# Order of work in the last attention slots: the inverse deviation ahead of the scaling on GpSimd, the exponentials ahead of the third normalisation and the weight casts on ScalarE

## The chip, the cores and the metric

The kernel runs on one core of a Trainium2 chip. The metric is the device time of one execution in microseconds, as the median of several runs. A profile of one execution, taken by the hardware profiler, stands beside it.

## What is computed

One decoder block over 8 batches of 128 tokens with 512 features. Each of the three sublayers reads a layer norm of the residual x and adds to x.

```python
x = x + attn(layernorm(x))      # gelu(x @ ((w1^T w2^T) * sparse_mask) + b2)
x = x + xattn(layernorm(x), ctx)  # 32 query heads, 8 key/value heads of 128, rope, softmax, @ wo
x = x + ffn(layernorm(x))       # silu(x W1) * (x W3), then W2; each W is a tiled 1/4 plus a rank-2 term
```

## The kernel before, in words

All matrix products are made of fp32 numbers that are split in a high part (a cast to fp32r, on ScalarE) and a low part (the difference, on VectorE or GpSimd), and three products of these are summed; the lines L258, L259 and L260 are these three for every product. Each engine has a program of its own, and the programs meet by counting semaphores. Every engine works through its program strictly in the order written, so the order is written by hand.

The cross attention runs in slots n = 0 to 65. A slot is one batch with one key/value head (HG = 4 query heads), 64 pairs in all (SLOTS = 64); the work of a pair is spread over three slots. Slots 2 to 49 are a hardware loop, slots 50 to 65 are written out (tail_slots). With TAIL = 58, the last slots, 59 to 65, also prepare the feed-forward stage: the third layer norm, its transposes and the splitting of the feed-forward weights. In slot n of these last ones:

- TensorE computes the scores of n (L515), transposes the probabilities of n-1 (L526), projects the output of n-2 with wo (L258 to L260, out<-in `ps<-wo_h,o_h`), transposes a normalised batch (transpose_c, L502, from slot 60 on, batches 0 to 4), and multiplies probabilities n-1 with the values (`ps<-pT_h,vo_h`). Behind slot 64's stands lora_in(0) (L568). After slot 65 come the feed-forward tiles up(0), up(1), transpose_c(5), up(2), up(3), transpose_c(6) and so on.
- ScalarE copies the attention output of n-2 as its high part (o_h, L782), copies the transposed batch n-61 (split_c, L734), normalises batch n-60 (norm_c: shift L739, then the normalisation L746), casts the transposed probabilities of n-1 (split_p, L754), casts a part of the feed-forward weights (weights_hi: g1 in slot 60, g3 in 61, bg in 62, bu in 63, bd and g2 in 64; L760 to L773), and computes the four exponentials of n (L794). In slot 60 the weight cast stands behind the exponentials. norm_c(6) and norm_c(7) stand behind silu(0) and silu(1) of the feed-forward stage, after the load of the Silu table.
- VectorE makes o_l of n-2 (L1036, as soon as o_h is there), adds the mask and takes the maximum of n (L1053), corrects the cast of the probabilities of n-1 (pT_l, L1024), takes the statistics of batch n-59 (norm_stats, L904 to L910, which ends in vep), the reciprocal of the sums of the exponentials (L1072), the sum of split_c (L1031) and the addition to x (L1082).
- GpSimd scales the exponentials of n by the reciprocals (L1247, which counts normd), computes the inverse deviation of batch n-59 as vep to the power -0.5 (inverse_c, L1263, which counts powd), and computes low parts of weights: g1 in slot 61, g3 in 62 (L1284), bg in 63, bu in 64 (stack_lo, L1269).

What meets here: the transposes of n-1 wait for normd of n-1; the projection of n-2 waits for o_l; norm_c(b) waits for inverse_c(b), and from batch 2 on for transpose_c(b-2), since xn3 has two buffers; the copy o_h of n-2 waits for the product with the values, and everything behind it on ScalarE waits with it.

Of the kernel before, what the change touches and what calls it, by code (L numbers as in the profile page):

```python
# [22 lines left out]
B, S, D = 8, 128, 512  # L23
# [14 lines left out]
SLOTS = KV * B  # L38
# [49 lines left out]
def decoder_block(nc, stream, x, mask, consts, spmask, b2, w1q, w3q, w2q, a_cols, bg_rows, bu_rows,  # L88
                  a2_cols, b2_rows, out):
    with ExitStack() as ctx:  # L90
        def sem(name):
            return ctx.enter_context(nc.semaphore(name))

        def sb(scope, name, shape, dt=F32):
# [132 lines left out]
        agg, vepd, powd, xnd = sem("agg"), sem("vepd"), sem("powd"), sem("xnd")  # L227
# [7 lines left out]
        scored, masked, expd, recd, normd = (sem("scored"), sem("masked"), sem("expd"), sem("recd"),  # L235
                                             sem("normd"))
# [29 lines left out]
        def at(value, per_turn, turn):  # L266

            return value if turn is None else turn * per_turn + value
# [30 lines left out]
        def makes_values(n):  # L299

            return n < SLOTS and n // B % 2 == 0
# [22 lines left out]
        TAIL = SLOTS - B + 2  # L324
# [344 lines left out]
        def _(act):  # L669
# [17 lines left out]
            def load_table(function):  # L687

                act.activation(table_out[:, table_col[function]:table_col[function] + 1], minus_half[:, 0:1],
                               function)  # L690
# [39 lines left out]
            def split_c(b):  # L730
                act.wait_ge(t3, b + 1)
                if b >= 4:
                    act.wait_ge(umm, 1)
                act.copy(xc[:, :, (b % 4) * S:(b % 4 + 1) * S],  # L734
                         ps[:, t3_bank[b], :].rearrange("p (k t) -> p k t", k=KC)).then_inc(t3_out, 1)

            def norm_c(b):
                act.wait_ge(powd, B // 2 + B + 1 + b)
                act.activation(shift[:, b:b + 1], nmean[:, b:b + 1], ACT.Copy, scale=rstd[:, 2, b:b + 1])\  # L739
                   .then_inc(shifted, 1)  # L740
                act.wait_ge(shifted, b + 1)
                if b >= 2:
                    act.wait_ge(t3, b - 1)
                elif b == 0:
                    act.wait_ge(tile_mm, TE * 2 * KV)
                act.activation(xn3[:, b % 2, :], xres[:, b, :], ACT.Identity, bias=shift[:, b:b + 1],  # L746
                               scale=rstd[:, 2, b:b + 1]).then_inc(xnd, 1)

            def split_p(m, turn):

                act.wait_ge(pT, at(m + 1, BODY, turn))
                if m >= 1:
                    act.wait_ge(pv, at(m, BODY, turn))
                act.copy(pT_h[:], ps[:, 4, :]).then_inc(pT_hid, 1)  # L754

            def weights_hi(n):

                if n == TAIL + 2:
                    act.wait_ge(in_ff[0], 3 * 16)
                    act.copy(g1_h[:], g1_raw[:]).then_inc(g_hi, 1)  # L760
                if n == TAIL + 3:
                    act.copy(g3_h[:], g3_raw[:]).then_inc(g_hi, 1)
                if n == TAIL + 4:
                    act.wait_ge(in_ff[1], 2 * 16)
                    act.copy(bg_s[:], bg_raw[:]).then_inc(bs_hi, 1)
                if n == TAIL + 5:
                    act.copy(bu_s[:], bu_raw[:]).then_inc(bs_hi, 1)
                if n == SLOTS:
                    act.wait_ge(womm, SLOTS - B)
                    act.wait_ge(in_ff[2], 3 * 16)  # L770
                    act.copy(bd_s[:], bd_raw[:]).then_inc(bd_hi, 1)
                    act.copy(g2_h[:, 0:FT - 1, :], g2_raw[:, 0:FT - 1, :])
                    act.copy(g2_h[0:FQ - (FT - 1) * P, FT - 1, :], g2_raw[0:FQ - (FT - 1) * P, FT - 1, :])\  # L773
                       .then_inc(g2_hi, 1)

            def slot(n, turn=None):
                if n >= 2:
                    m = n - 2
                    act.wait_ge(pv, at(m + 1, BODY, turn))
                    if m >= 1:  # L780
                        act.wait_ge(womm, at(m, BODY, turn))
                    act.copy(o_h[:], ps[:, 5, :]).then_inc(o_hid, 1)  # L782
                if TAIL + 3 <= n <= SLOTS:
                    split_c(n - TAIL - 3)
                if n >= TAIL + 2:
                    norm_c(n - TAIL - 2)
                if 1 <= n <= SLOTS:
                    split_p(n - 1, turn)
                if n >= TAIL + 3:
                    weights_hi(n)  # L790
                if n < SLOTS:
                    act.wait_ge(masked, at(n + 1, BODY, turn))
                    for h in range(HG):
                        last = act.activation(pr[:, n % 2, h, :], pr[:, n % 2, h, :], ACT.Exp,  # L794
                                              bias=nmx[:, n % 2, h:h + 1], scale=-1.0,
                                              accum_out=rs[:, n % 2, h:h + 1])
                    last.then_inc(expd, 1)
                if n == TAIL + 2:
                    weights_hi(n)
                for c in chunks_of(n):  # L800
                    chunk(c, turn)
                if makes_values(n):
                    act.wait_ge(vmm, at(value_count(n), VPT, turn))
                    if n >= 2:
                        act.wait_ge(pv, at(n - 1, BODY, turn))
                    act.copy(values_of(n)[0], ps[:, 7, 0:P])
                    act.copy(values_of(n + B)[0], ps[:, 7, P:2 * P]).then_inc(v_hid, 1)
# [57 lines left out]
                slot(n)  # L865
            split_sum(0)
            split_c(4)
            load_table(ACT.Silu)
            act.wait_ge(in_ff[3], 16)
            for i in range(2 * UPS):  # L870
                silu(i)
                if i < 2:
                    norm_c(6 + i)
                if not alone(i):
                    weigh(i)
                if i == UPS:
                    take_lora(0)
                if i == 1:
                    split_c(5)
                if i == 3:  # L880
                    split_c(6)
                if i == 5:
                    split_c(7)
                if i == 7:
                    split_sum(1)
                if i == UPS + 4:
                    split_v(0)
                if i == UPS + 5:
                    split_gs(1, 0)
                elif i % 4 == 0 and i and i != UPS + 4:  # L890
                    split_gs((i // 4 - 1) // FT, (i // 4 - 1) % FT)
# [307 lines left out]
        def _(pool):  # L1199
# [43 lines left out]
            def slot(n, turn=None):  # L1243
                if n < SLOTS:

                    pool.wait_ge(recd, at(n + 1, BODY, turn))
                    pool.tensor_tensor(pr[:, n % 2], pr[:, n % 2],  # L1247
                                       rc[:, n % 2, :].rearrange("p (h a) -> p h a", a=1)
                                       .to_broadcast([P, HG, P]), ALU.mult).then_inc(normd, 1)
                for c in chunks_of(n):  # L1250
                    chunk(c, turn)
                for t in tiles_of(n):
                    add_rope(t, turn)
# [7 lines left out]
            def inverse_c(b):  # L1261
                pool.wait_ge(vepd, 2 * B + b + 1)
                pool.tensor_tensor(rstd[:, 2, b:b + 1], vep[:, 2, b:b + 1], minus_half[:, 0:1], ALU.pow)\  # L1263
                    .then_inc(powd, 1)
# [6 lines left out]
                pool.wait_ge(done, 1)  # L1271

            for n in tail_slots:
                slot(n)
                if n >= TAIL + 1:
                    inverse_c(n - TAIL - 1)
                if TAIL + 3 <= n <= TAIL + 4:

                    i = n - TAIL - 3
                    hi, lo, raw = ((g1_h, g1_l, g1_raw), (g3_h, g3_l, g3_raw))[i]  # L1280
                    pool.wait_ge(g_hi, i + 1)
                    for piece in range(2):
                        cols = slice(piece * FF // 2, (piece + 1) * FF // 2)
                        pool.tensor_tensor(lo[:, cols], raw[:, cols], f(hi[:, cols]), ALU.subtract)\  # L1284
                            .then_inc(g_lo, 1)
                if n == TAIL + 5:
                    pool.wait_ge(powd, B // 2 + B + n - TAIL)
                    stack_lo(bg_s, bg_raw, bs_hi, 1, bg_lod)
                if n == SLOTS:
                    pool.wait_ge(powd, B // 2 + B + n - TAIL)  # L1290
                    stack_lo(bu_s, bu_raw, bs_hi, 2, bu_lod)
# [110 lines left out]
```

## Time and profile before

| | us |
|---|---|
| median of three runs | 725.23 (725.17 to 725.58) |
| profiled execution as a whole | 726.06 |
| its span, first to last instruction | 723.9 |

| engine | busy, us | share of the span |
|---|---|---|
| TensorE matmuls (PE) | 703.9 | 97% |
| TensorE weight loads (PEld) | 585.3 | 81% |
| VectorE (DVE) | 489.6 | 68% |
| ScalarE (ACT) | 308.6 | 43% |
| GpSimd (POOL) | 353.4 | 49% |

The shares are averages over stages. The slots 59 to 65 lie between 602 and 644 us of the span; in that stretch ScalarE is far busier than its average. In the timelines, "start, us, engine, line, operation, out<-in, count" is followed by the engine's idle time before the instruction and what ended it.

### The profile page before, as it was taken

How to read it: one execution, taken by the hardware profiler on the slowest of the kernel's cores; microseconds unless marked ns; L12 is line 12 of the kernel's file. 1: busy time of each engine (PE TensorE's matmuls, PEld its weight loads, DVE VectorE, ACT ScalarE, POOL GpSimd, SP SyncE). 2: the span in 40 equal slices, each digit the busy share in tenths (PEclk: the TensorE clock that was granted, in tenths of full speed). 3: DMA queues.
4: the chain of work that ended last, by engine and by line, in shares of the span. 5: the costliest groups of instructions: out<-in, count | busy, mean ns of one | idle time of the engine just before them, and what ended most of it. 6: DMA issues, size and time to landing. Idle time of an engine off the chain costs nothing. (4 is left out here: it accounts for less than half of the span.)

```text
span 723.9 us, 11822 instructions
## 1 busy us (share of the span) xinstructions
PE 703.9 (97%) x3634; PEld 585.3 (81%) x3634; DVE 489.6 (68%) x1293; ACT 308.6 (43%) x917; POOL 353.4 (49%) x300
## 2 busy tenths in 40 slices
PE   8799999999999999999999999999999999899997
PEld 6677888888888888888888888888888887676674
DVE  5877766666666566667656666676666567779865
ACT  5553234343534342434343434343444336875431
POOL 1698634353546243536452425464444243577633
PEclk9899999999999999999999999999999999999999
DMA  8533111111111100101120011121100006000011
GB/s 294 183 87 88 43 32 30 31 43 30 45 45 43 30 29 29 43 29 44 43 58 16 29 29 43 29 57 47 43 18 27 1 1 199 1 1 1 0 59 58
DMA packets 19630, 35.50 MB, mean 49 GB/s; under 512 B 2635, under 2 KB 3659, under 8 KB 19587
## 3 DMA queue, kind: packets, MB, share of 16 engines
q1 hardware_dynamic: 19587, 35.01, 15.9%
q8 instruction: 17, 0.28, 0.2%
q14 instruction: 26, 0.21, 0.1%
HBM read 32.91 MB, written 2.10 MB: 48 GB/s over the span
## 5 line engine op out<-in xcount | busy, mean ns | idle before, releaser
L1247 POOL TENSOR_TENSOR pr<-pr,rc 128x512 f32<-128x512 f32 x64 | 66.6, 1041 | 293.8 <-DVE rc L1072 293.8
L754 ACT CAST pT_h<-ps 128x512 fp32r<-128x512 f32 x64 | 37.5, 585 | 240.9 <-PE ps L526 240.9
L1024 DVE TENSOR_TENSOR pT_l<-ps,pT_h 128x512 fp32r<-128x512 f32 x64 | 44.3, 692 | 104.6 <-ACT pT_h L754 104.5
L258 PE MATMUL ps<-wo_h,o_h 128*128 128x512 f32 x256 | 106.5, 416 | 1.2 <-DVE o_l L1036 1.0
L1218 POOL TENSOR_TENSOR qr<-qr,rot 128x512 f32<-128x512 f32 x80 | 102.6, 1290 | 9.9 <-DVE rot L978 9.9
L258 PE MATMUL ps<-xT_h,wq_h 128*128 128x512 f32 x256 | 104.1, 407 | 0.8 <-DVE rot L978 0.7
L794 ACT ACTIVATE pr<-pr,nmx 128x128 f32<-128x128 f32 x256 | 99.7, 393 | 11.9 <-DVE nmx L1053 11.9
L260 PE MATMUL ps<-xT_h,wq_l 128*128 128x512 f32 x256 | 100.3, 392 | 0.0
L260 PE MATMUL ps<-wo_h,o_l 128*128 128x512 f32 x256 | 100.2, 391 | 0.0
L259 PE MATMUL ps<-wo_l,o_h 128*128 128x512 f32 x256 | 100.2, 391 | 0.0
L259 PE MATMUL ps<-xT_l,wq_h 128*128 128x512 f32 x256 | 99.7, 390 | 0.0
L515 PEld LDWEIGHTS ps<-qr 128*128 128x128 f32 x512 | 66.9, 191 | 5.2
L515 PE MATMUL ps<-qr 128*128 128x128 f32 x512 | 67.4, 274 | 0.0
L975 DVE TENSOR_TENSOR qr<-ps,cst 128x512 f32<-128x512 f32 x80 | 55.3, 691 | 14.1 <-PE ps L260 13.1
L1053 DVE CUSTOM_DVE_ANT_0 pr<-ps,maskq 128x128 f32<-128x128 f32 x256 | 58.5, 284 | 3.2 <-issue 3.2
L258 PEld LDWEIGHTS ps<-wo_h,o_h 128*128 128x128 f32 x256 | 48.2, 188 | 11.2 <-DVE o_l L1036 2.6
L260 PEld LDWEIGHTS ps<-wo_h,o_l 128*128 128x128 f32 x256 | 48.1, 188 | 11.0
L260 PEld LDWEIGHTS ps<-xT_h,wq_l 128*128 128x128 f32 x256 | 48.0, 188 | 10.4
L258 PEld LDWEIGHTS ps<-xT_h,wq_h 128*128 128x128 f32 x256 | 48.3, 189 | 10.0 <-issue 1.8
L977 DVE TENSOR_TENSOR rot<-ps,cst 64x512 f32<-64x512 f32 x80 | 55.4, 693 | 1.1
L978 DVE TENSOR_TENSOR rot<-ps,cst 64x512 f32<-64x512 f32 x80 | 54.7, 684 | 1.1
L259 PEld LDWEIGHTS ps<-wo_l,o_h 128*128 128x128 f32 x256 | 48.4, 189 | 8.3 <-issue 0.2
(156 smaller groups left out, 1516.2 us busy)
## 6 DMA issues: line engine op xcount, KB each, us to landing
stg<-in_stream SPq DMA_DIRECT2D x96, 256.0 KB, 2.6
xres<-in_x SPq DMA_DIRECT2D x8, 256.0 KB, 6.9
out<-ost SPq DMA_DIRECT2D x8, 256.0 KB, 2.1
spm<-in_spmask SPq DMA_DIRECT2D x1, 1024.0 KB, 7.8
g_raw<-in_w1q SPq DMA_DIRECT2D x1, 688.0 KB, 4.6
g_raw<-in_w3q SPq DMA_DIRECT2D x1, 688.0 KB, 6.3
bg_raw<-in_bg_rows SPq DMA_DIRECT2D x1, 516.0 KB, 7.8
bu_raw<-in_bu_rows SPq DMA_DIRECT2D x1, 516.0 KB, 9.2
```

Of the source, the lines that this page charges most:

```text
L258: pe.matmul(dst, a_hi, b_hi, start=first, stop=False)
L259: pe.matmul(dst, a_hi, b_lo, start=False, stop=False)
L260: return pe.matmul(dst, a_lo, b_hi, start=False, stop=last)
L515: mm = pe.matmul(scores[:, n % 2, h, :], qr[:, n // 4 % 2, 1 + h, cols], qr[:, n // 4 % 2, 0, cols], start=True, stop=True)
L794: last = act.activation(pr[:, n % 2, h, :], pr[:, n % 2, h, :], ACT.Exp, bias=nmx[:, n % 2, h:h + 1], scale=-1.0, accum_out=rs[:, n % 2, h ...
L975: dve.tensor_tensor(qr[:, half % 2, e, :].rearrange("p (b s) -> p b s", b=4), src, table(0, DK, cosT), ALU.mult)
L977: dve.tensor_tensor(dst[0:h], src[h:DK], table(h, DK, sinT), ALU.mult)
L978: dve.tensor_tensor(dst[h:DK], src[0:h], table(0, h, sinT), ALU.mult).then_inc(rope_mul, 1)
L1024: dve.tensor_tensor(pT_l[:], ps[:, 4, :], f(pT_h[:]), ALU.subtract).then_inc(pT_lod, 1)
L1053: last = dve.tensor_tensor_reduce(pr[:, n % 2, h, :], scores[:, n % 2, h, :], maskq[:, b, :], -1.0, HIGHEST, ALU.add, ALU.min, nmx[:, n % ...
L1218: pool.tensor_tensor(qr[:, half % 2, e, :], qr[:, half % 2, e, :], rot[:, t % 2, :], ALU.add)\
L1247: pool.tensor_tensor(pr[:, n % 2], pr[:, n % 2], rc[:, n % 2, :].rearrange("p (h a) -> p h a", a=1) .to_broadcast([P, HG, P]), ALU.mult).t ...
```

## The change

On ScalarE, in slots 59 to 64, the normalisation of batch n-59 (one batch, so one slot, earlier than before) and the weight cast stand behind the exponentials of n, where before the normalisation of batch n-60 and the cast stood ahead of them. norm_c(6) moves ahead of the table load, and norm_c(7) from behind silu(1) to behind silu(0). On GpSimd, the inverse deviation of a slot stands ahead of its scaling. One wait of GpSimd in slot 63 is counted by the scaling (normd) in place of the inverse deviation (powd). Nothing is computed differently.

```diff
@@ ScalarE, slot(n)
                 if TAIL + 3 <= n <= SLOTS:
                     split_c(n - TAIL - 3)
-                if n >= TAIL + 2:
-                    norm_c(n - TAIL - 2)
                 if 1 <= n <= SLOTS:
                     split_p(n - 1, turn)
-                if n >= TAIL + 3:
-                    weights_hi(n)
                 if n < SLOTS:
                     act.wait_ge(masked, at(n + 1, BODY, turn))
                     for h in range(HG):
...
                     last.then_inc(expd, 1)
-                if n == TAIL + 2:
+                if TAIL + 1 <= n <= SLOTS:
+                    norm_c(n - TAIL - 1)
+                if n >= TAIL + 2:
                     weights_hi(n)
@@ ScalarE, after the slots
             split_sum(0)
             split_c(4)
+            norm_c(6)
             load_table(ACT.Silu)
             act.wait_ge(in_ff[3], 16)
             for i in range(2 * UPS):
                 silu(i)
-                if i < 2:
-                    norm_c(6 + i)
+                if i == 0:
+                    norm_c(7)
                 if not alone(i):
                     weigh(i)
@@ GpSimd
             for n in tail_slots:
-                slot(n)
                 if n >= TAIL + 1:
                     inverse_c(n - TAIL - 1)
+                slot(n)
...
                 if n == TAIL + 5:
-                    pool.wait_ge(powd, B // 2 + B + n - TAIL)
+                    pool.wait_ge(normd, SLOTS)
                     stack_lo(bg_s, bg_raw, bs_hi, 1, bg_lod)
```

## Rows read from the trace of the kernel before

**Rows 1.** The page's first part: busy time (share of the span) and count by engine

```profile
PE 703.9 (97%) x3634; PEld 585.3 (81%) x3634; DVE 489.6 (68%) x1293; ACT 308.6 (43%) x917; POOL 353.4 (49%) x300
```

**Rows 2.** TensorE's waits: line <- releaser: us in all, times, longest

```profile
PE ps L258 <- DVE xT_l L929: 2.9, 1, 2.9
...
PE ps L526 <- POOL pr L1247: 2.3, 3, 1.4
```

**Rows 3.** Timeline of TensorE, slots 60 to 65: transposes, scores, last projection

```profile
608.47 1.05 PE L515 MATMUL ps<-qr 128*128 128x128 f32 x8
609.36 0.60 PE L526 MATMUL ps<-cst,pr 128*128 128x128 f32 x4
...
614.92 0.60 PE L526 MATMUL ps<-cst,pr 128*128 128x128 f32 x4
...
620.99 0.65 PE L526 MATMUL ps<-cst,pr 128*128 128x128 f32 x4 [0.31 <-POOL pr L1247]
...
627.27 0.66 PE L526 MATMUL ps<-cst,pr 128*128 128x128 f32 x4 [0.55 <-POOL pr L1247]
...
633.54 0.66 PE L526 MATMUL ps<-cst,pr 128*128 128x128 f32 x4 [1.42 <-POOL pr L1247]
...
641.23 0.79 PE L258 MATMUL ps<-wo_h,o_h 128*128 128x512 f32 x1
```

**Rows 4.** Timeline of ScalarE, slot 63 and the start of slot 64

```profile
625.86 0.58 ACT L782 CAST o_h<-ps 128x512 fp32r<-128x512 f32 x1
...
627.75 0.29 ACT L739 ACTIVATE shift<-nmean,rstd 128x1 f32<-128x1 f32 x1 [0.82 <-POOL rstd L1263]
628.08 0.82 ACT L746 ACTIVATE xn<-xres,shift,rstd 128x512 f32<-128x512 f32 x1
628.80 0.57 ACT L754 CAST pT_h<-ps 128x512 fp32r<-128x512 f32 x1
629.27 1.34 ACT L767 CAST bu_s<-bu_raw 96x1376 fp32r<-96x1376 f32 x1
630.51 0.40 ACT L794 ACTIVATE pr<-pr,nmx 128x128 f32<-128x128 f32 x1
...
632.16 0.58 ACT L782 CAST o_h<-ps 128x512 fp32r<-128x512 f32 x1
632.64 0.59 ACT L734 COPY xc<-ps 128x512 f32<-128x512 f32 x1
```

**Rows 5.** Timeline of GpSimd, slot 63: scaling, then inverse deviation

```profile
626.17 1.04 POOL L1247 TENSOR_TENSOR pr<-pr,rc 128x512 f32<-128x512 f32 x1 [1.45 <-DVE rc L1072]
627.17 0.55 POOL L1263 TENSOR_TENSOR rstd<-vep,cst 128x1 f32<-128x1 f32 x1
```

**Rows 6.** Timeline of VectorE, slot 59: o_l, first mask, statistics, variance

```profile
604.20 0.68 DVE L1036 TENSOR_TENSOR o_l<-ps,o_h 128x512 fp32r<-128x512 f32 x1
604.80 0.28 DVE L1053 CUSTOM_DVE_ANT_0 pr<-ps,maskq 128x128 f32<-128x128 f32 x1
...
606.24 0.68 DVE L904 BATCH_NORM_STATS2 stats<-xres 128x6 f32<-128x512 f32 x1
...
607.25 0.14 DVE L910 TENSOR_SCALAR vep<-mv 128x1 f32<-128x1 f32 x1
```

**Rows 7.** Timeline, all engines, 648 to 651 us: start of the feed-forward stage

```profile
648.11 0.60 PE L502 MATMUL ps<-cst,xn 128*128 128x128 f32 x4
648.31 0.60 ACT L822 ACTIVATE sil<-ps 128x512 f32<-128x512 f32 x1 [0.17 <-PE ps L592]
...
648.94 0.69 DVE L1111 TENSOR_TENSOR gate<-ps,sil 128x512 f32<-128x512 f32 x1 [1.04 <-ACT sil L822]
...
650.40 0.39 PE L258 MATMUL ps<-xs_h,g_h 128*128 128x512 f32 x1
```

**Rows 8.** Two windows: busy (count) by engine, PEclk, DMA share, GB/s

```profile
20.00:30.00 10.00, 7.40 (x24) 5.95 (x25) 7.75 (x17) 5.60 (x11) 5.83 (x5) 0.66 0.64 201
...
627.30:633.60 6.30, 4.88 (x24) 3.58 (x24) 4.50 (x18) 5.45 (x14) 4.84 (x5) 1.00 0.00 0
```

## Prediction

> **What bounds the kernel now.** I read the page's table of engines first: TensorE is busy for 97% of the span [rows 1], so the edit can only win what TensorE idles, and it costs what it makes TensorE idle in addition. Then TensorE's waits [rows 2]: three waits of L526, the transposes of the probabilities, for GpSimd's scaling come to 2.3 us. They are the only idle that this edit aims at. The timeline of TensorE places them: the transposes of slots 60 to 64 start at 609.36, 614.92, 620.99, 627.27 and 633.54 [rows 3]. From slot 60 to 61 nothing is waited for, so an undisturbed round of TensorE is 5.56 us. The next two rounds are 6.07 and 6.28. The last, 6.27, has no scores in it (the scores take 609.36 less 608.47 = 0.89), so its floor is 4.67. Over the floor stand 0.51 + 0.72 + 1.60 = 2.83 us. This is the most that perfect ordering of these slots can win.
>
> ScalarE's timeline shows why [rows 4]. In slot 63 it waits 0.82 for the inverse deviation (L1263), then does shift, normalisation, cast of pT, cast of a weight, and only then the exponentials, on which reciprocal, scaling and transposes wait. On GpSimd [rows 5] the inverse deviation stands behind the 1.00 of the scaling. So the exponentials do wait for other work. The question is what else ScalarE owes in a round, because it is nearly full: there the copy of the output sum (L782) starts at 632.16, one round of 6.30 us after 625.86.
>
> **The change, part by part.** No instruction is added or removed, no DMA moves and SP's queue is untouched; only orders on ScalarE and GpSimd change.
>
> (a) GpSimd: the inverse goes ahead of the scaling. It starts 1.00 us earlier in relation to the scaling, and the scaling is up to 0.51 later (626.17 to 627.17 and the inverse's 0.55 with its overlap) when the sums are ready at once. In slot 59, VectorE's variance ends at 607.25 + 0.14 = 607.39 [rows 6]. With 0.1 us to GpSimd (my estimate; the handovers in the rows are 0.03 to 0.06) the inverse runs 607.49 to 608.04, and the scaling, 1.04 long, from about 608.00 to 609.04. The transposes want it at 609.36 [rows 3], so some 0.3 us of cover is left and the price is nothing. Were the inverse slower by more than that cover, TensorE would pay the rest one for one. In slot 63 the correction of bg now waits for the last scaling (normd), which is the instruction right ahead of it on GpSimd; behind it are the sixth inverse and the correction of bu, and up(0) waits for both corrections. Scaling and inverse together are as long in either order, so I charge nothing; the cover is TensorE's slots 64 and 65.
>
> (b) ScalarE: exponentials ahead of normalisation and weight cast. The exponentials gain shift, normalisation and cast, 0.33 + 0.72 + 1.24 [rows 4], and the 0.82 of waiting. But the same work now stands between the exponentials and the next slot's output copy L782. Behind that copy are VectorE's o_l and TensorE's output projection, and, because VectorE does o_l ahead of the masks, the next scores' masks and exponentials too. I lay one round out, counted from the start of L782, with steps taken start to start:
> - copy ends 0.58 [rows 4]; o_l starts 0.62, handed over in 0.04;
> - o_l to masks 0.60 (604.20 to 604.80), masks to statistics 1.44 (604.80 to 606.24) [rows 6], so statistics start at 2.66 and, 1.15 later (606.24 to 607.39), the variance is there at 3.81;
> - the masks start at 1.22 and are over some 0.9 later (an estimate: within the 1.44 VectorE has the cast correction of pT besides), so the exponentials run 2.15 to 3.80 (1.65 from 630.51 to 632.16 [rows 4]). ScalarE meanwhile has only two copies of 0.48 and 0.47 to do, so it idles some 0.7 us for the masks;
> - inverse 3.91 to 4.46, with 0.1 of handover (the estimate of (a)) and 0.55 [rows 5]; shift 4.49 (GpSimd to ScalarE took 0.03: 627.17 + 0.55 to 627.75);
> - normalisation 4.82, cast 5.54, next L782 at 6.78.
> So ScalarE idles about 0.7 us twice in each round (for the masks, and for statistics plus inverse) and has 0.48 + 0.48 + 0.47 + 1.65 + 0.33 + 0.72 + 1.24 = 5.4 us of work. A round becomes 6.78 us, where it was 6.30 before and where TensorE's floor is 5.56.
>
> Now the position. In slot 59 the inverse ends at 608.04 by (a); shift 608.07, normalisation 608.40, L782 at 609.12, and 1.36 behind its start (worked out below) the projection at 610.48, where the transposes leave TensorE free at 609.36 + 0.66 = 610.02: 0.46 late. Slots 60 to 63 are four rounds: L782 of slot 64 starts at 609.12 + 4 x 6.78 = 636.24. The output projection follows 0.58 + 0.04 + 0.69 + 0.05 = 1.36 later, at 637.60. Before, it followed the transposes at 633.54 + 0.66 = 634.20. Difference: +3.40 us. The 2.83 of waits for the scaling are indeed gone in this sum, but new waits for o_l of about 1.2 us in slots 61 to 63 and of 2 in slot 64 (which has no scores) have taken their place. Behind 634.20 TensorE worked without a gap in the trace of before, so there is nothing to absorb it.
>
> (c) Slot 64 and 65. The sixth normalisation now stands in slot 64 ahead of the down weights' casts. The steps from L782 at 636.24 are: copies 0.96, pT's cast 0.57, handover 0.04, correction 0.60, statistics 1.15, inverse 0.65, shift and normalisation 0.03 + 1.05, and the casts of 2048 columns, 1.24 x 2048 / 1376 = 1.85 (an estimate from the cast of 1376). The last L782 starts at 643.1, and the last projection could start at 644.5. TensorE itself comes to it 641.23 - 634.20 = 7.03 after the one before [rows 3], at 644.6. I take nothing, but the cover is used up, and a further slip would be paid whole; I allow 0.5.
>
> (d) The last two normalisations. norm_c(6) goes ahead of the table load; it ends the load near sil(0)'s own time, which I count as nothing. norm_c(7) now follows sil(0), and it waits for transpose_c(5), which TensorE does only after up(1). Behind it stands sil(1). In old times: transpose_c(5) at 648.11 + 0.60 = 648.71, normalisation 0.72, so sil(1) at 649.47 instead of 648.31 [rows 7], 1.16 later. Its gate moves from 648.94 to 650.10, ends 650.79, and up(3), which started at 650.40, waits for it: +0.45. ScalarE and VectorE then enter the following tiles later than TensorE, so up(4) may wait again, bounded by 1.16 in all; I take 0.2 more. Bounds for (d): 0 to 1.16, value 0.65. VectorE slips along, so no later wait for a gate gives this back.
>
> **Sum.** 3.40 + 0.65 = +4.05 us. The profiled execution took 726.06 as a whole, 723.9 of it span, and would become 730.1. The median of the runs is 0.83 below that execution, so the forecast is 725.23 + 4.05 = 729.3.
>
> **A rule of the skill.** What the rows show first: after TensorE's longest wait, 2.9 us for xT_l [rows 2], the granted clock over 20 to 30 us was 0.66 of full speed [rows 8], a mixture of 1.2 and 2.4 GHz. The 1.42 us wait at 633.54 [rows 3] left the clock at 1.00 [rows 8]. The Trainium skill (TensorE: Matmul & The Clock Gate, Part 1) says that the gate follows how busy the array has recently been, so that idleness brings the half rate back. By that rule, my new waits, closer together than any of before, could bring it down; by the trace alone, up to 1.4 us of waiting, it stays at full and the sum stands.
>
> **The rivals.**
> 1. Faster, at 723.5 (722.8 to 723.8), chance 0.06. Place: the two idle stretches of ScalarE in its round. If scores and statistics are ready when it comes to them, its round is its 5.4 us of work, TensorE's 5.56 binds, and the edit wins 2.83 less 0.46 of the start and 0.65 of (d): 1.7 us. The point of decision is a round of (634.20 - 1.36 - 609.12) / 4 = 5.93 us: below it these slots win, above it they lose. For it speaks that ScalarE's sum of work is under TensorE's round; against it that o_l stands ahead of the masks on VectorE, and that all steps from L782 to the variance are in a chain whose rows I have.
> 2. No difference, 725.2, within 1.45 us, chance 0.07. Either the round comes out between 5.6 and 6.1 (5.93 plus or minus 1.45 / 4, less what (d) costs), with half of ScalarE's idleness not there, or the edit doesn't bring the exponentials forward, because another wait already holds them. Against the first stand the steps above; against the second, that the exponentials of slot 63 started right behind the cast [rows 4], with no wait of their own.
> 3. The clock falls in the new waits. Over the 10 us after the long wait the clock was lacking 0.34, that is 3.4 us [rows 8]. Time 729.3 + 3.4 = 732.7, chance 0.07. Against it: the waits that I expect are at most 2.0 us, the one that was followed by a low clock was 2.9.
>
> **How the numbers follow.** Each handover that I estimated enters four times; 0.1 us a round is 0.4 in all. The forecast's own case, chance 0.80, has (d) from 0 to 1.16, (c) from 0 to 0.5 and these 0.4 either way: 725.23 + 3.40 - 0.4 = 728.2 to 725.23 + 3.40 + 0.4 + 1.16 + 0.5 = 730.7. The two stretches of ScalarE's idleness are differences of long chains, and 0.15 us in each round would be 0.6 more, so the range is 727.6 to 731.0. A measurement of this kernel can tell about 0.2%, 1.45 us, from no change. Slower by more than that: 0.80 + 0.07 = 0.87. Same: 0.07. Faster: 0.06.
>
> **What would show it.** In the profile after: the transposes of L526 no longer wait for GpSimd; L258 in slots 61 to 64 waits for o_l, about 1.2, 1.2, 1.2 and 2 us; L782 starts every 6.8 us; L794 waits some 0.7 for nmx and L739 some 0.7 for rstd in each slot; L258 of up(3) waits for a gate. A wait of 0.6 or more for scaling, rounds of L782 below 6.3 us, or a granted clock under 1 between 605 and 645 us would each refute its step.

## The result, and the profile after

The changed kernel takes 730.07 us (median of six executions, 728.12 to 730.72) against 725.2 us (six, 724.35 to 726.37) before: a ratio of 1.0066, with a 95% interval of 1.0056 to 1.0076. It is slower by 0.66%, and the forecast was 729.3 in a range of 727.6 to 731.0. The profiled execution took 729.63 as a whole, 727.5 of it span, against 726.06 and 723.9.

TensorE's busy time has not grown (702.9 us, 703.9 before); the span is 3.6 us longer, so what was added is waiting. The page's first part and TensorE's waits, line <- releaser: us in total, times, longest (the counterparts of [rows 1] and [rows 2]):

```profile
span 727.5 us, 11822 instructions
PE 702.9 (97%) x3634; PEld 584.7 (80%) x3634; DVE 489.0 (67%) x1293; ACT 309.1 (42%) x917; POOL 353.7 (49%) x300
...
PE ps L258 <- DVE o_l L1035: 7.2, 6, 1.9
...
PE ps L258 <- DVE gate L1110: 1.7, 4, 0.7
```

The waits of L526 for GpSimd's scaling, 2.3 us in [rows 2], no longer appear at all. In their place the output projection waits for o_l, 7.2 us in six waits, of which one of 1.0 was there before. The timeline of TensorE, the counterpart of [rows 3], shows where:

```profile
602.93 0.60 PE L526 MATMUL ps<-cst,pr 128*128 128x128 f32 x4
...
610.04 0.50 PE L258 MATMUL ps<-wo_h,o_h 128*128 128x512 f32 x1 [0.49 <-DVE o_l L1035]
...
616.79 0.50 PE L258 MATMUL ps<-wo_h,o_h 128*128 128x512 f32 x1 [1.26 <-DVE o_l L1035]
...
623.54 0.50 PE L258 MATMUL ps<-wo_h,o_h 128*128 128x512 f32 x1 [1.26 <-DVE o_l L1035]
...
630.29 0.50 PE L258 MATMUL ps<-wo_h,o_h 128*128 128x512 f32 x1 [1.28 <-DVE o_l L1035]
...
637.04 0.50 PE L258 MATMUL ps<-wo_h,o_h 128*128 128x512 f32 x1 [1.95 <-DVE o_l L1035]
...
644.12 0.73 PE L258 MATMUL ps<-wo_h,o_h 128*128 128x512 f32 x1
```

The projections of slots 60 to 64 come 6.75 us after each other. The reason is a round of ScalarE, here slot 62 of the changed kernel in its timeline (compare [rows 4]; three more exponentials and their read-outs are left out):

```profile
622.19 0.57 ACT L782 CAST o_h<-ps 128x512 fp32r<-128x512 f32 x1
622.67 0.59 ACT L734 COPY xc<-ps 128x512 f32<-128x512 f32 x1
623.14 0.60 ACT L754 CAST pT_h<-ps 128x512 fp32r<-128x512 f32 x1
624.36 0.40 ACT L790 ACTIVATE pr<-pr,nmx 128x128 f32<-128x128 f32 x1 [0.62 <-DVE nmx L1052]
...
626.66 0.29 ACT L739 ACTIVATE shift<-nmean,rstd 128x1 f32<-128x1 f32 x1 [0.64 <-POOL rstd L1262]
626.99 0.82 ACT L746 ACTIVATE xn<-xres,shift,rstd 128x512 f32<-128x512 f32 x1
627.71 1.32 ACT L765 CAST bg_s<-bg_raw 96x1376 fp32r<-96x1376 f32 x1
628.94 0.57 ACT L782 CAST o_h<-ps 128x512 fp32r<-128x512 f32 x1
```

The two idle stretches, here 0.62 for the masks (nmx) and 0.64 for the inverse deviation (rstd), are there in each of the slots 60 to 63 (0.62 to 0.69, and 0.64). The copy of the output, which VectorE and TensorE wait for, has nothing to wait for on its own account; it is late because what stands ahead of it is late.

Executions begin this stretch at slightly different times (602.93 here, 603.33 before). The difference comes from parts of the kernel that the change doesn't touch: TensorE's transposes (L441) at 33 us are already 0.26 us apart (33.47 here, 33.73 before). So I measure from the transposes of slot 59, ahead of everything that the change touches, to the start of the last additions of the output. Before:

```profile
718.67 2.48 DVE L1156 TENSOR_TENSOR ost<-ps,xres 128x512 f32<-128x512 f32 x4 [0.65 <-PE ps L625]
```

and after:

```profile
722.18 2.49 DVE L1155 TENSOR_TENSOR ost<-ps,xres 128x512 f32<-128x512 f32 x4 [0.65 <-PE ps L625]
```

Before, this way was 718.67 - 603.33 = 115.34 us. After, it is 722.18 - 602.93 = 119.25: 3.91 us more, of which (637.04 - 602.93) - (634.20 - 603.33) = 3.24 lie ahead of slot 64's projection and 0.67 behind it.

### The profile page after: what moved, and what is told of

Its sections match the earlier page's. It is cut to its first block and busy times, and to the rows that moved or that the text cites. A ratio compares the mean times of both kernels' runs of the same rounds, so it can differ in the third digit from the quotient of the medians.

```text
span 727.5 us, 11822 instructions
## 1 busy us (share of the span) xinstructions
PE 702.9 (97%) x3634; PEld 584.7 (80%) x3634; DVE 489.0 (67%) x1293; ACT 309.1 (42%) x917; POOL 353.7 (49%) x300
## 5 line engine op out<-in xcount | busy, mean ns | idle before, releaser
L1035 DVE TENSOR_TENSOR o_l<-ps,o_h 128x512 fp32r<-128x512 f32 x64 | 44.0, 687 | 23.0 <-ACT o_h L782 12.3
```

## The experiments

Theory A is that of the prediction: the order of ScalarE's round, with two waits in it, sets the slots. The rivals were that GpSimd's new order is the loss (B), that ScalarE is simply full and its order counts for nothing (C), that the late normalisations carry the loss (D), and that anything behind the exponentials costs its length (E). All ratios are to the kernel before on the same chip; "way" is the distance just defined, from the profile.

| kernel | median, us | before, us | ratio (95% interval) | way, us | way against before |
|---|---|---|---|---|---|
| GpSimd's part alone | 723.90 | 725.22 | 0.9978 (0.9966 to 0.9989) | 114.39 | -0.95 |
| ScalarE's part alone | 736.27 | 725.22 | 1.0145 (1.0124 to 1.0166) | 126.90 | +11.56 |
| changed, norms 6 and 7 moved back | 729.50 | 725.22 | 1.0050 (1.0031 to 1.0070) | 120.20 | +4.86 |
| before, cast behind the exponentials | 722.77 | 725.22 | 0.9963 (0.9949 to 0.9978) | 113.44 | -1.90 |
| changed, statistics first | 725.88 | 725.15 | 1.0010 (1.0001 to 1.0019) | 116.47 | +1.13 |
| changed, cast in the wait for the masks | 724.49 | 725.15 | 0.9989 (0.9980 to 0.9998) | 114.58 | -0.76 |
| changed, cast in the wait for the inverse | 725.73 | 725.15 | 1.0011 (1.0002 to 1.0020) | 116.25 | +0.91 |
| cast behind the exponentials, and GpSimd's part | 723.54 | 725.15 | 0.9977 (0.9968 to 0.9985) | 113.45 | -1.89 |
| changed, once more | 729.91 | 725.12 | 1.0065 (1.0052 to 1.0078) | 119.33 | +3.99 |
| norms moved back, once more | 728.40 | 725.12 | 1.0053 (1.0039 to 1.0067) | 118.66 | +3.32 |
| changed, TensorE's waits filled | 728.91 | 725.12 | 1.0050 (1.0037 to 1.0063) | 119.32 | +3.98 |
| norms moved back, waits filled | 728.12 | 725.12 | 1.0039 (1.0026 to 1.0052) | 118.59 | +3.25 |

**GpSimd's part alone.** The two hunks of the diff on GpSimd, ScalarE as before.

> GpSimd's part of the change alone (inverse deviation ahead of the scaling, and the wait for the last scaling); ScalarE as in the kernel before. Theory A (a round of ScalarE's order, with its two waits, sets the slots): ScalarE's wait of 0.82 for the inverse goes, so the exponentials come earlier and the scaling only 0.5 later; TensorE's waits for the scaling shrink from 0.51 + 0.72 + 1.60 to about 0.5 + 0 + 1.4, total -0.9 us, 724.3. Rival B (the loss of the change comes from the scaling, which now waits for the inverse): +3 us or more, with waits of the transposes for GpSimd.

It is faster, by 0.2%, and the way is 0.95 us shorter, as theory A had it. Its waits on TensorE in the slots:

```profile
PE ps L526 <- POOL pr L1247: 1.6, 2, 1.2
PE ps L258 <- DVE o_l L1036: 1.0, 1, 1.0
```

Three waits for the scaling of 2.3 us have become two of 1.6; the wait for o_l stands in slot 59 and was there before. Rival B falls.

**ScalarE's part alone.** The hunks on ScalarE, GpSimd as before.

> ScalarE's part of the change alone, GpSimd as in the kernel before. Theory A: the inverse that ScalarE waits for stands behind the scaling, 1.0 us plus a handover later than in the changed kernel, in each of five rounds; rounds of about 8.0 us from output copy to output copy, +10 us in all, 735. Rival B (the loss comes from GpSimd's order): no loss, 725 or less. Rival C (ScalarE is simply full, and the order of its work counts for nothing): the same as the changed kernel, +4 to +5 us.

The loss is larger than that of the whole change. ScalarE waits 1.88 for the inverse in place of 0.64, and the copies of the output come 7.97 us apart. This answers to theory A and not to B or C. GpSimd's part, worth 0.95 us by itself, is worth 126.90 - 119.25 = 7.65 us together with ScalarE's. The way grew by 11.56, 1.5 more than the +10 expected; the clock accounts for this (below).

```profile
625.55 0.58 ACT L782 CAST o_h<-ps 128x512 fp32r<-128x512 f32 x1
...
631.26 0.29 ACT L739 ACTIVATE shift<-nmean,rstd 128x1 f32<-128x1 f32 x1 [1.88 <-POOL rstd L1262]
...
633.53 0.57 ACT L782 CAST o_h<-ps 128x512 fp32r<-128x512 f32 x1
```

**The late normalisations moved back.**

```diff
             split_c(4)
-            norm_c(6)
             load_table(ACT.Silu)
...
                 silu(i)
-                if i == 0:
-                    norm_c(7)
+                if i < 2:
+                    norm_c(6 + i)
```

> The changed kernel, but the normalisations 6 and 7 stand where they stood before (behind silu 0 and silu 1). Theory A with my step (d): the third silu's delay and TensorE's waits at up(3) and up(4) go, 0.75 us less than the changed kernel, and slots 60 to 64 keep their rounds of 6.75: +3.3 to +4.0 us against before. Rival D (most of the loss lies in the late normalisations and the table load behind them): +1 us or less. If step (d) was wrong: the same as the changed kernel, +4.8.

The median is 4.28 us above the kernel before, more than the +3.3 to +4.0 expected; rival D falls. The profile seemed to speak against step (d) too: the way was 0.95 longer than the changed kernel's, not 0.75 shorter. But the row of the projection in slot 64 showed something that no order explains: its products grow slower in the middle.

```profile
635.68 0.50 PE L258 MATMUL ps<-wo_h,o_h 128*128 128x512 f32 x1 [1.95 <-DVE o_l L1034]
...
636.71 0.39 PE L259 MATMUL ps<-wo_l,o_h 128*128 128x512 f32 x1
636.94 0.54 PE L260 MATMUL ps<-wo_h,o_l 128*128 128x512 f32 x1
637.28 0.63 PE L258 MATMUL ps<-wo_h,o_h 128*128 128x512 f32 x1
637.71 0.63 PE L259 MATMUL ps<-wo_l,o_h 128*128 128x512 f32 x1
```

From 637.28 on they come 0.43 apart instead of 0.23. The window says the same of the clock (busy time and count of TensorE, weight loads, VectorE, ScalarE, GpSimd, then the granted clock, DMA share and GB/s):

```profile
635.00:640.00 5.00, 4.32 (x13) 3.32 (x14) 2.91 (x7) 2.45 (x6) 3.32 (x3) 0.70 0.00 0
```

0.70 is a mixture of full speed (2.4 GHz) and half (1.2 GHz). The clock had fallen behind the 1.95 us wait and the shorter ones ahead of it. transpose_c(4) starts at 639.84, 4.16 behind the projection, where it is 2.86 in the other slots. Some 1.3 us are lost there and 0.2 after it (this way is 120.20 - 118.66 = 1.54 longer than that of the same kernel in a second profile, further down). ScalarE's part alone shows it twice, behind waits of 2.49 and 3.34: from projection to transpose_c 4.45 and 4.43. The first of these is taken up, as ScalarE held the next projection anyway; the second accounts for the 1.5 us above the +10 expected. A wait of 2.51 between these two left the clock at full: the products behind it come 0.23 apart, and transpose_c is 2.89 behind the projection. The rows are from the timeline of TensorE, and between them stands the window behind the first wait:

```profile
618.93 0.50 PE L258 MATMUL ps<-wo_h,o_h 128*128 128x512 f32 x1 [2.49 <-DVE o_l L1035]
...
620.00:625.00 5.00, 5.00 (x22) 4.08 (x21) 2.76 (x8) 3.09 (x11) 3.31 (x4) 0.71 0.00 0
...
634.89 0.50 PE L258 MATMUL ps<-wo_h,o_h 128*128 128x512 f32 x1 [2.51 <-DVE o_l L1035]
...
642.86 0.50 PE L258 MATMUL ps<-wo_h,o_h 128*128 128x512 f32 x1 [3.34 <-DVE o_l L1035]
```

Four more kernels with the clock in mind follow at the end.

**The cast behind the exponentials, everything else as before.**

```diff
                     split_p(n - 1, turn)
-                if n >= TAIL + 3:
-                    weights_hi(n)
                 if n < SLOTS:
...
                     last.then_inc(expd, 1)
-                if n == TAIL + 2:
+                if n >= TAIL + 2:
                     weights_hi(n)
```

> The kernel before with one edit: in slots 61 to 63 the weight cast stands behind the exponentials, as it did in slot 60; normalisation and GpSimd as before. Theory A: normalisation and its wait fill the time in which the masks are made, the exponentials come 1.24 us earlier, and the cast ends before the product with the values does: rounds of about 5.6 us, TensorE's own, waits for the scaling nearly gone, -1.9 us, 723.3. Rival E (anything behind the exponentials delays the output copy and costs its length, the cast 1.24 in each of three slots): +1 to +3 us.

The ratio is 0.9963, the way 1.90 shorter: faster than both kernels, and rival E falls. The median, -2.45 us, is somewhat better than the -1.9 expected. A round of its ScalarE, slot 62:

```profile
618.31 0.58 ACT L782 CAST o_h<-ps 128x512 fp32r<-128x512 f32 x1 [0.23 <-PE ps L260]
618.79 0.59 ACT L734 COPY xc<-ps 128x512 f32<-128x512 f32 x1
619.27 0.31 ACT L739 ACTIVATE shift<-nmean,rstd 128x1 f32<-128x1 f32 x1
619.61 0.82 ACT L746 ACTIVATE xn<-xres,shift,rstd 128x512 f32<-128x512 f32 x1
620.33 0.57 ACT L754 CAST pT_h<-ps 128x512 fp32r<-128x512 f32 x1
620.80 0.40 ACT L792 ACTIVATE pr<-pr,nmx 128x128 f32<-128x128 f32 x1
...
622.36 1.32 ACT L765 CAST bg_s<-bg_raw 96x1376 fp32r<-96x1376 f32 x1
623.86 0.58 ACT L782 CAST o_h<-ps 128x512 fp32r<-128x512 f32 x1 [0.18 <-PE ps L260]
```

The same instructions as in the changed kernel's round, in 5.55 us instead of 6.75. The normalisation of the batch before stands in the time in which VectorE makes the masks, so from slot 60 on ScalarE waits neither for masks nor for the inverse; the copy of the output now waits for TensorE, and TensorE waits for o_l only in slot 64 (0.64) and, as before, in slot 59.

**Statistics first.** On VectorE of the changed kernel, the statistics ahead of the correction of pT:

```diff
-                if 1 <= n <= SLOTS:
-                    split_p(n - 1, turn)
                 if n >= TAIL + 1:
                     dve.wait_ge(accd, n - 2)
                     norm_stats(2, n - TAIL - 1)
+                if 1 <= n <= SLOTS:
+                    split_p(n - 1, turn)
```

> The changed kernel, but VectorE takes the statistics of batch n-59 ahead of its correction of the probabilities' cast (pT_l) in slots 59 to 65. The variance comes about 0.6 us earlier, the correction about 1.15 later; nobody on TensorE needs the correction before the product with the values. Theory A: ScalarE's second wait, 0.64 for the inverse deviation, nearly goes, rounds of output copy to output copy shrink from 6.75 to about 6.15, and the total falls by about 2.7 from the changed kernel: +1.2 to +2 against before. Rival C (ScalarE is full, its idle time is not the cause): the same as the changed kernel, +4 to +5.

The output copies come 6.16 us apart (613.82, 619.98, 626.13, 632.29), and ScalarE's wait for the inverse is gone but for slot 64. The way is 2.78 shorter than the changed kernel's 119.25, and at +1.13 against before just better than the +1.2 to +2 expected; the median, +0.7, more so. The second wait was worth its length in each round, though ScalarE has exactly the same work: against rival C.

```profile
ACT pr L790 <- DVE nmx L1052: 3.3, 5, 1.2
...
ACT shift L739 <- POOL rstd L1262: 1.6, 1, 1.6
```

**The cast in one or the other wait.** The changed kernel with its weight cast between split_p and the exponentials:

```diff
                     split_p(n - 1, turn)
+                if n >= TAIL + 2:
+                    weights_hi(n)
                 if n < SLOTS:
...
                     norm_c(n - TAIL - 1)
-                if n >= TAIL + 2:
-                    weights_hi(n)
```

> The changed kernel, but the weight cast stands between the cast of the probabilities and the exponentials, where ScalarE waits about 0.65 for the masks; the normalisation stays behind the exponentials. The same work in the same round, only placed in the idle time. Theory A: the cast fills the first wait and exponentials come 0.6 later, so that the inverse is there when they end: rounds of about 5.6 us, TensorE's own; -1.4 in the slots, +0.75 from the late normalisation 7, total -0.7 (724.5). Rival C (work alone sets the round): no change against the changed kernel, +4 to +5.

and with cast and normalisation exchanged behind the exponentials:

```diff
                     last.then_inc(expd, 1)
-                if TAIL + 1 <= n <= SLOTS:
-                    norm_c(n - TAIL - 1)
                 if n >= TAIL + 2:
                     weights_hi(n)
+                if TAIL + 1 <= n <= SLOTS:
+                    norm_c(n - TAIL - 1)
```

> The changed kernel, but with weight cast and normalisation exchanged behind the exponentials, so that the cast fills ScalarE's wait for the inverse deviation, not the one for the masks. Theory A: the second wait of 0.64 goes and the first stays, rounds of about 6.05 to 6.1 us: 2.8 less than the changed kernel, +1 to +1.9 against before. Rival C: the same as the changed kernel.

The first is 4.67 us shorter than the changed kernel on the way (expected: 4.6; its copies are 5.54 to 5.64 apart), the second 3.00 shorter (expected 2.8; its copies are 6.00 apart). The second is thus slightly better than the +1 to +1.9 expected: +0.91 on the way, +0.58 in the median. Moving one cast of 1.24 us in a round of equal work decides between +4 and -0.8 us. Rival C falls, and both idle stretches are priced.

**GpSimd's part on top of the better order.**

> The kernel with the cast behind the exponentials and the normalisation ahead of them, with GpSimd's part of the change added (inverse deviation ahead of the scaling). Theory A: with the cast out of the way ScalarE no longer waits for the inverse in a way that holds the exponentials, so GpSimd's order is worth nothing more: the same as without it, -2 to -2.5 against before (722.8). If GpSimd's part were worth its 0.9 to 1.3 us by itself wherever it stands: -3 to -3.5.

The way is 113.45 against 113.44: worth nothing there. The ratios, 0.9977 and 0.9963, have intervals that meet (0.9968 to 0.9985 and 0.9949 to 0.9978); the median, -1.61 us, falls short of the -2 to -2.5 expected. The better order alone has no wait of ScalarE for rstd left in these slots, so there is nothing for GpSimd's part to shorten.

**The clock.** Four kernels on one chip. The filler is in TensorE's program, behind the transposes of the probabilities:

```diff
                     mm.then_inc(pT, 1)
+                if TAIL + 3 <= n <= SLOTS:
+                    for i in range(6 if n == SLOTS else 4):
+                        pe.matmul(ps[:, 3, 0:P], idle[:], idle[:], start=True, stop=True)
```

> The changed kernel once more, unedited, to have its time and a second profile from the same chip as the next three. Theory F (in part of the executions the granted clock falls behind TensorE's new waits, as it did in the profile of the kernel with normalisations 6 and 7 moved back, where slot 64 ran at the low clock and took 1.6 us more): times spread between about 728 and 731, and the median is above the sum 729.1 to 729.3 that the profile's rounds give. Rival G (the rounds are a little longer than in the profile, in every execution): a narrow spread around 730.

> The kernel with the normalisations 6 and 7 moved back once more, for a second profile. If this profile has the full clock in slot 64, the way from slot 59's transposes to the last output addition should be 118.5 us (3.9 - 0.75 = 3.15 more than before, 0.75 less than the changed kernel's 119.25). If step (d) of the prediction was wrong it is 119.2 even at full clock.

> The changed kernel with 4 extra products of a zero tile (6 in slot 64) on TensorE, between the transposes of the probabilities and the output projection of slots 61 to 64, into a bank that nobody reads; they take about 0.9 us of the 1.2 that TensorE waits there, so no order and no wait of another engine changes. Theory F: TensorE has no gap over 1 us in these slots, the clock stays at full in all executions, the spread shrinks and the median falls by 0.5 to 1 from the changed kernel, 729.2 to 729.5. Rival G: the same median as the changed kernel.

> The kernel with the normalisations 6 and 7 moved back, with the same extra products. Theory A with step (d) and theory F: no low clock in slot 64, the way from slot 59's transposes to the last output addition is 118.5 us, 0.75 less than the changed kernel's, and the median is 0.6 to 0.9 below that of the changed kernel with the extra products. If step (d) was wrong: no difference between these two.

With the filler, the changed kernel's way is what it was, 119.32 (119.33 without), but its median is 728.91, below the 729.2 to 729.5 expected. One execution took 1650.33 us; the other five lie between 728.64 and 729.10, with a median of 728.80. Without the filler they lie between 728.93 and 730.14 with a median of 729.91. The end of its way:

```profile
721.31 2.48 DVE L1158 TENSOR_TENSOR ost<-ps,xres 128x512 f32<-128x512 f32 x4 [0.65 <-PE ps L628]
```

The kernel with the normalisations moved back has two groups of times without filler, 728.14 to 728.54 and 730.13 to 730.53, and only 727.24 to 728.52 with it; its median falls by 0.28 us only. Its window in slot 64, with the filler, has the full clock:

```profile
635.00:640.00 5.00, 4.40 (x23) 3.46 (x22) 3.67 (x8) 2.45 (x6) 3.34 (x3) 1.00 0.00 0
```

Of the eleven executions without the filler six took more than 729.5 us, of the ten with it none (the one of 1650.33 left out). This supports theory F and speaks against G. It is not shown directly: both profiles of the changed kernel have a clock of 1.00 in all of these slots, and no profile shows it with the low clock there. Nor do the times say where in an execution they were lost. The start of the kernel is a rival: slot 59's transposes lie between 601.20 and 603.33 us in the fourteen profiles, in a part that no edit touches, with a granted clock of 0.66 to 1.00 over 20 to 30 us; and the kernel before, which has none of the new waits, spreads from 724.39 to 726.57 on the same chip. How much of the medians belongs to the slots therefore stays open.

Step (d) is settled by the other pairs, all at the full clock: 119.33 - 118.66 = 0.67 and 119.32 - 118.59 = 0.73 us.

## Why the prediction was right, and what it missed

- **What bounds the kernel, and the gain on offer.** Right. The waits for the scaling are gone, and nothing else was won. The best order tried wins 1.90 of the 2.83 us.
- **(a) GpSimd.** Right in that it costs nothing. What I didn't carry through is that it wins 0.95 us by itself; only ScalarE's part makes the change a loss.
- **(b) The round.** 6.78 us forecast, 6.75 measured. Waits of 0.7 twice forecast, 0.62 and 0.64 measured. New waits of 0.46, 1.2, 1.2, 1.2 and 2.0 forecast, 0.49, 1.26, 1.26, 1.28 and 1.95 measured. +3.40 up to slot 64's projection forecast, +3.24 measured; the 0.16 are four times the 0.03 of the round, and slot 59. One reading was off without touching the sum: the transposes of slot 60 take 0.60 in the rows, not 0.66, so the first new wait should have been 0.52.
- **(c) Slot 65.** The forecast was no cost with no cover left. The last projection starts at 644.12 without a wait; o_l is done at 644.07 by VectorE's row (643.38 + 0.69).
- **(d) The late normalisations.** +0.65 forecast (0.45 at up(3) and 0.2 more), 0.67 to 0.73 measured. The rows quoted give 0.39 for up(3) (650.79 less 650.40); the 0.45 has a handover of 0.06 in it that isn't named. Counted from slot 64's projection, up(3) starts 16.68 us behind it where it was 16.20, 0.48 later, and 0.19 more are lost up to the last addition. The wait of up(3) stands in the timeline of the changed kernel, with the normalisation that waits for transpose_c(5), silu(1) behind it and the gate:

```profile
650.95 0.60 PE L502 MATMUL ps<-cst,xn 128*128 128x128 f32 x4
...
651.64 0.82 ACT L746 ACTIVATE xn<-xres,shift,rstd 128x512 f32<-128x512 f32 x1 [1.37 <-PE ps L502]
...
652.37 0.57 ACT L820 ACTIVATE sil<-ps 128x512 f32<-128x512 f32 x1
652.98 0.69 DVE L1110 TENSOR_TENSOR gate<-ps,sil 128x512 f32<-128x512 f32 x1 [2.24 <-ACT sil L820]
...
653.72 0.51 PE L258 MATMUL ps<-xs_h,g_h 128*128 128x512 f32 x1 [0.31 <-DVE gate L1110]
```

- **The rival of the clock.** This is the step that missed. I took it as a case apart, chance 0.07 and 3.4 us, and held it unlikely because my waits were shorter than the one of 2.9 that had been followed by a low clock. The changed kernel's own profiles stayed at 1.00, but with nearly the same waits another kernel fell to 0.70 in one of its two profiles, behind a wait of 1.95, at a cost of about 1.5 us. Filling the waits took 1.0 us off the changed kernel's median (729.91 to 728.91). The sum of 4.05 agrees with the 3.91 of the profile, while its medians lie 4.87 and 4.79 us above those of the kernel before. A low clock in part of the executions would explain the difference; this is argued from the filler and not shown, and a share can come from the start of the kernel. The length of the longest wait, my argument, is no guide, as the start of the changed kernel's second profile shows (a row of TensorE's timeline, and the window of 20 to 30 us):

```profile
22.18 0.50 PE L258 MATMUL ps<-at_h,xT_h 128*128 128x512 f32 x1 [3.13 <-DVE xT_l L928]
...
20.00:30.00 10.00, 7.08 (x34) 5.63 (x34) 9.64 (x22) 6.59 (x13) 6.30 (x6) 1.00 0.64 212
```

A wait of 3.13 us was followed by the full clock here, one of 2.92 by 0.66 before. The Trainium skill (TensorE: Matmul & The Clock Gate, Part 1) says that the clock follows how busy the array has been of late. These runs agree with it in so far as the length of one wait did not decide. Why one execution of the same kernel falls and the next does not is not shown.

- **The rival on the faster side.** Its point of decision was a round of 5.93 us. Rounds of 6.00 and 6.16 put slot 64's projection 0.23 and 0.49 us later than before (31.10 and 31.36 us behind slot 59's transposes, against 30.87), so over four rounds the point lies between 5.94 and 6.04. A round near 5.6 gives -0.76 on the way in spite of (d).
- **The range.** Its upper end does not follow from its own terms: 730.7 and the 0.6 for the two idle stretches give 731.3, not 731.0. Every execution of the changed kernel lies below either.

## What to carry to other kernels

Moving work from ahead of the critical instructions to behind them helps only as far as something waits there anyway. Lay the engine's round out as a loop, from one instruction to the same one in the next slot, and look for the waits that the new order exposes: here two idle stretches of 0.6 us in a round with 5.4 us of work on ScalarE, where TensorE needs 5.56 per round. Filler work (here a normalisation whose inputs are a slot old) belongs in such stretches, and an urgent copy should have nothing that waits ahead of it; the order that does this (the cast alone moved behind the exponentials) is faster than the kernel before by 0.37% and than the changed one by about 1%.

## What was not expected of the hardware

TensorE's granted clock fell without a long wait. Two of the fourteen profiles have 5 us windows of 0.70 and 0.71 of full speed in these slots, one behind waits of 1.26, 1.26, 1.25 and 1.95 us, the other behind 1.00, 1.71 and 2.49. The first kernel has 1.00 throughout these slots in its next profile, with waits that differ by 0.04 us at most, and in other places waits of 2.51 and 3.13 were followed by the full clock. Four products of zeros in each of the waits of slots 61 to 63 and six in slot 64, useless work, went with a median 1.0 us lower for the changed kernel and 0.3 us lower for the one with the normalisations moved back.
